# Reordered x steps in an FFN's up pass, and one half of h scaled on GpSimd in its down pass

## The edit

Three functions of the up pass take the x tile's steps ahead of the weight pieces' in a slot: the turn on TensorE (and its place in the order of PSUM buffers), and on ScalarE the copy, the rounding and the normalising of x. For part B of h in the down pass, and for the first tile's B at slot 92, the multiply by the inverses goes from VectorE to GpSimd (ahead of that iteration's issues of attention weights), and ScalarE lowers the result by 2^-64 in an instruction of its own before it rounds. The second FFN's first x tiles are made inside attention in both kernels; the diff does not touch them.

```diff
--- before.py
+++ after.py
@@ -509,13 +509,13 @@
 
     def up_tensor(t):
         for s in range(SLOTS):
-            for i in grids_in(s - 1):
-                t.wait_ge(*at("w_quantised", i))
-                turn0(t, ("w", i), wq[i % 3], 0, WPIECES[i][3] // 128)
             if XSTEP.get(s - 1, -1) >= 0:
                 i = XSTEP[s - 1]
                 t.wait_ge(*at("xq_made0", i))
                 turn0(t, ("x", i), xq0, 0, 8)
+            for i in grids_in(s - 1):
+                t.wait_ge(*at("w_quantised", i))
+                turn0(t, ("w", i), wq[i % 3], 0, WPIECES[i][3] // 128)
             n = s - LEAD
             if 0 <= n < NGU:
                 i, c = GU[n]
@@ -563,9 +563,9 @@
 
         out = []
         for s in range(SLOTS):
-            out += [("w", i) for i in grids_in(s - 1)]
             if XSTEP.get(s - 1, -1) >= 0:
                 out += [("x", XSTEP[s - 1])]
+            out += [("w", i) for i in grids_in(s - 1)]
         return out + [("h", i, q) for i in range(NT) for q in range(3)]
 
     def turn1(t, key, src, s0, n):
@@ -926,9 +926,9 @@
         attention_scalar(s)
         ffn_scalar(s, 1)
 
-    def lower_round(s, x, name, *key):
-
-        s.wait_ge(*at(name + "_scaled", *key))
+    def lower_round(s, x, name, *key, scaled=None):
+
+        s.wait_ge(*at(scaled or name + "_scaled", *key))
         done(s.activation(x, x, AF.Identity, scale=P_M64), name + "_lowered", *key)
         s.wait_ge(*at(name + "_lowered", *key))
         done(s.activation(x.bitcast(I32), x.bitcast(I32), AF.Identity,
@@ -968,8 +968,6 @@
                     s.wait_ge(*at("h_made0", n - 2))
                 done(s.activation(sg0[n % 2][:, 0:mw], psg[n % 2][:, 0:mw], AF.Silu),
                      "silu0", n)
-            for i in grids_in(k - 1):
-                w_out(i)
             if XSTEP.get(k - 1, -1) >= 0:
                 i = XSTEP[k - 1]
                 u = TURN0[("x", i)]
@@ -987,13 +985,18 @@
                         s.wait_ge(*at("xq_made0", i - 2))
                     done(s.activation(xn0[i % 2][:], xin0[i % 4][:], AF.Identity,
                                       bias=r[:, 2:3], scale=r[:, 1:2]), "x_normed0", i)
+            for i in grids_in(k - 1):
+                w_out(i)
             for i in rounds_in(k):
                 lower_round(s, wl[i % 5][:, 0:WPIECES[i][3]], "w", i)
             if k in HSTEP:
                 round_h0(s, *HSTEP[k])
 
     def round_h0(s, k, p):
-        round_bits(s, h_half(k, p), "h0", k, p)
+        if p == "A":
+            round_bits(s, h_half(k, p), "h0", k, p)
+        else:
+            lower_round(s, h_half(k, p), "h0", k, p, scaled="h0B_scaled")
 
     def down_scalar(s):
         for k in range(1, NT + 1):
@@ -1339,9 +1342,9 @@
     def inverse_h0(v, k, p):
         v.wait_ge(*at(f"ld_hin{k % 3}", k))
         if k >= 1:
-            v.wait_ge(*at("h0_scaled", k - 1, p))
-        block_scale(v, "h0", h_half(k, p), HP[p][1] // 16, bmh0, shh0[p][k % 2], ivh0[p],
-                      k, p)
+            v.wait_ge(*at("h0_scaled" if p == "A" else "h0B_scaled", k - 1, p))
+        (block_scale if p == "A" else block_inverse)(
+            v, "h0", h_half(k, p), HP[p][1] // 16, bmh0, shh0[p][k % 2], ivh0[p], k, p)
 
     def grid_h0(v, k, p):
         o, w = HP[p]
@@ -1589,9 +1592,13 @@
         attention_pool(g)
         ffn_pool(g, 1)
 
-    def scale_blocks(g, x, iv, nb, name, *key):
+    def scale_blocks(g, x, iv, nb, name, *key, scaled=None):
         g.wait_ge(*at(name + "_inv", *key))
-        done(g.tensor_tensor(wb(x), wb(x), over16(iv, nb), ALU.mult), name + "_scaled", *key)
+        done(g.tensor_tensor(wb(x), wb(x), over16(iv, nb), ALU.mult),
+             scaled or name + "_scaled", *key)
+
+    def scale_h0(g, k):
+        scale_blocks(g, h_half(k, "B"), ivh0["B"], HP["B"][1] // 16, "h0", k, "B", scaled="h0B_scaled")
 
     def up_pool(g):
         for s in range(SLOTS):
@@ -1606,9 +1613,12 @@
             for i in pieces_in(s):
                 w = WPIECES[i][3]
                 scale_blocks(g, wl[i % 5][:, 0:w], wiv[i % 2], w // 16, "w", i)
+            if HSTEP.get(s) == (0, "B"):
+                scale_h0(g, 0)
 
     def down_pool(g):
         for k in range(1, NT):
+            scale_h0(g, k)
             if k == 3:
                 g.wait_ge(*at("gu0", NGU - 1))
                 g.wait_ge(*at("h_made0", NGU - 1))
```

## The program it belongs to

```python
def fp4_quant_dequant(x):                 # blocks of 16 along the last dim
    scale = max(max|block| / 6, 1e-12)
    return nearest_on_grid(|x / scale|) * sign(x) * scale
def fp4_linear(x, w):
    return einsum('bsk,nk->bsn', fp4_quant_dequant(x), fp4_quant_dequant(w))
def ffn(x):                               # w_gate, w_up [2816, 1024]; w_down [1024, 2816]
    h = silu(fp4_linear(x, w_gate)) * fp4_linear(x, w_up)
    return fp4_linear(h, w_down)
def attention(x):                         # 16 heads of 64, causal, linear (no softmax)
    q, k = lrpe(x @ Wq), lrpe(x @ Wk)     # silu, then rotary
    out = (tril(q @ k.T) @ (x @ Wv)) * sigmoid(x @ Wg1 @ Wg2)
    return layernorm(out, gamma, beta) @ Wo
x = x + 0.5 * ffn(layernorm(x))           # x [8, 2048, 1024] float32
x = x + attention(layernorm(x))
x = x + 0.5 * ffn(layernorm(x))
```

## The kernel as it stood

| | us |
|---|---|
| median of 3 runs | 1620.35 (1616.75 to 1694.99) |
| the profiled execution | 1631.67 |
| its span on the slowest core (core 7) | 1630.1 |
| busy TensorE / VectorE / ScalarE / GpSimd | 1401.2 / 1150.1 / 777.4 / 303.2 |
| the up pass, then its last slots, in the span | 0 to about 476, to about 530 |
| the down pass in the span | about 530 to 742 |

### Profiler output for the unedited kernel

The page is one execution under the profiler, slowest core; times in us unless marked ns, Lnnn a source line. Parts: engine busy times, 40 slices in busy tenths (PEclk is TensorE's granted clock), DMA queues, the critical chain, the costliest instruction groups (busy, mean ns, idle before and its releaser), DMA issues.

```text
span 1630.1 us, 26599 instructions; the slowest of 8 cores (1616.6 to 1630.1 us)
## 1 busy us (share of the span) xinstructions
PE 1401.2 (86%) x8800; PEld 765.6 (47%) x8800; DVE 1150.1 (71%) x1534; ACT 777.4 (48%) x997; POOL 303.2 (19%) x377
## 2 busy tenths in 40 slices
PE   1367889999885887888899999966999999999996
PEld 1133344445553443445566666633554555555553
DVE  7877766888666997964666666655777677677662
ACT  5774554678752443432455555533443343343431
POOL 5442113455520110100221222110000000000000
PEclk9978778899997999999899999998999999999998
DMA  6545324578852799945222211154200100100100
GB/s 201 162 147 163 104 78 159 158 229 254 234 184 83 198 269 278 269 126 195 78 79 79 79 66 40 59 195 167 85 27 27 53 26 27 52 27 27 40 14 26
DMA packets 54934, 194.12 MB, mean 119 GB/s; under 512 B 6608, under 2 KB 8912, under 8 KB 50960
## 3 DMA queue, kind: packets, MB, share of 16 engines
q1 hardware_dynamic: 49968, 183.76, 34.6%
q0 software_dynamic: 4832, 8.65, 3.3%
HBM read 135.50 MB, written 65.54 MB: 123 GB/s over the span
## 4 chain that ended last, share of the span: by engine, by line
PE 65%; DVE 18%; issue 8%; DMA 4%; ACT 4%; DVEq 1%; SPq 0%; POOL 0%; ACTq 0%; POOLq 0%
PE psd L621 9%; PE psg L600 9%; PE psu L600 9%; PE psg L532 6%; PE psd L556 6%; PE psP L688 6%; PE psu L532 6%; PE psP L709 3%; PE psT L506 3%; DMA hin<-s_h 2%; DVE wbm L1239 2%; DVE wq L1257 2%; PE psT L576 2%; DMA wl<-wdown 2%; DVE hq L1257 2%
## 5 line engine op out<-in xcount | busy, mean ns | idle before, releaser
L1594 POOL TENSOR_TENSOR wl<-wl,wiv 128x1024 f32<-128x1024 f32 (+1 forms) x68 | 169.6, 2494 | 204.0 <-DVE wiv L1245 204.0
L532 PE MATMUL psg<-Wcg,xqT 128*128 128x512 bf16 (+1 forms) x768 | 194.0, 402 | 12.6 <-DVE hc L1304 6.8
L532 PE MATMUL psu<-Wcu,xqT 128*128 128x512 bf16 (+1 forms) x768 | 183.5, 386 | 0.0
L600 PE MATMUL psg<-Wg,xqT 128*128 128x512 bf16 (+1 forms) x768 | 168.7, 363 | 4.2 <-DVE hA L1407 2.7
L600 PE MATMUL psu<-Wu,xqT 128*128 128x512 bf16 (+1 forms) x768 | 168.6, 362 | 0.0
L556 PE MATMUL psd<-Wd,hqT 128*128 128x512 bf16 x704 | 164.0, 391 | 0.0
L621 PE MATMUL psd<-Wd,hqT 128*128 128x512 bf16 x704 | 157.0, 383 | 1.4 <-ACT hqT L1065 1.4
L506 PE MATMUL psT<-ident,wq 128*128 128x128 bf16 x528 | 49.0, 247 | 93.9 <-DVE wq L1257 78.3
L532 PEld LDWEIGHTS psg<-Wcg,xqT 128*128 128x128 bf16 x768 | 78.0, 106 | 94.7 <-issue 58.8
L532 PEld LDWEIGHTS psu<-Wcu,xqT 128*128 128x128 bf16 x768 | 79.4, 103 | 90.7 <-issue 44.8
L600 PEld LDWEIGHTS psu<-Wu,xqT 128*128 128x128 bf16 x768 | 75.4, 98 | 77.9 <-issue 1.6
(11 more groups left out here) (136 smaller groups left out, 2508.9 us busy)
## 6 DMA issues: line engine op xcount, KB each, us to landing
hin<-s_h SPq DMA_DIRECT2D x16, 1408.0 KB, 10.6
s_h<-hc SPq DMA_DIRECT2D x80, 256.0 KB, 4.4
xin<-x SPq DMA_DIRECT2D x32, 512.0 KB, 7.2
wl<-wgate SPq DMA_DIRECT2D x22, 512.0 KB, 4.3
wl<-wup SPq DMA_DIRECT2D x22, 512.0 KB, 4.4
wl<-wdown SPq DMA_DIRECT2D x16, 512.0 KB, 4.9
s_x<-xin SPq DMA_DIRECT2D x16, 512.0 KB, 11.3
xl<-s_x SPq DMA_DIRECT2D x16, 512.0 KB, 4.6
```

Source lines behind the costliest of these rows:

```text
L532: m = t.matmul(ps[n % 2][:, 0:mw], xqT0[i][:, kk * 128:(kk + 1) * 128], Wc[w][c % 3][:, kk * mw:(kk + 1) * mw], start=(kk == 0), stop=(kk ...
L600: m = t.matmul(ps[n % 2][:, 0:mw], xT[:, kk * 128:(kk + 1) * 128], z["W" + w][:, DK * m0 + kk * mw:DK * m0 + (kk + 1) * mw], start=(kk == ...
L1594: done(g.tensor_tensor(wb(x), wb(x), over16(iv, nb), ALU.mult), name + "_scaled", *key)
```

## Measured

Run time went down by 1.0%.

The kernel with the change takes 1603.11 us (median; the kernel before, measured with it, 1621.99 us). The medians are 19 us apart; the ratio is 0.9896, with a 95% interval of 0.9851 to 0.9941, or about 17 us less. Medians here also count executions in which one die ran slower throughout; the ratios leave those out. The profiled execution took 1603.86 us, its slowest core (core 5) 1602.3 us.

The account below looks back on a forecast made before the run. VectorE was taken to pace the down pass where transfers keep up, full DMA engines to limit it later. Down pass -11, up pass -9 and slot 92 +3 sum to -17 us, so 1603 us, range 1587 to 1619.

Parts of the forecast that it names:

- -11 us in the down pass: Down pass: moving part B's multiply takes 1.49 us per tile off VectorE for 15 of 16 tiles; 11 us gained.
- -9 us in the up pass: Up pass: x's turn fits into TensorE's idle time; about 6 us over seven rounds, perhaps 3 in the first slots.
- +3 us at slot 92: Slot 92: ScalarE waits for GpSimd and the extra pass, costing about 3 us once on the chain.
- 0.9 us in each of seven rounds: Up pass, tiles 4 to 15: x's 1.06 us turn fits into TensorE's 3.11 us idle time; about 6 us gained.
- the crowded first slots: First slots of the up pass: turning x first gains perhaps 3 us there.
- The wait for the weight piece: Up pass: TensorE's 3.11 us idle time for a weight piece was to stay, even with x first.
- 1.3 us for each of about eight tiles: Down pass: about eight tiles were to give 1.3 us each, from 1.49 us per tile off VectorE.
- half of it or nothing for the rest: Down pass: the other tiles wait for the load of h, giving perhaps half of 1.3 us or nothing.
- The rival: Down pass: B's longer ScalarE path delays copies 2 us or more a tile, TensorE waits; about 1655 us, chance 0.04.

## Looking back

### Why the prediction was right, and where its terms were off

The forecast was 1603 us, from -11 us in the down pass, -9 us in the up pass and +3 us at slot 92, in the up pass's last slots, where part B of the first tile of h is prepared. The measured time is 1603.11 us. The main cause is the sum of two parts of about equal size. Taken alone and compared at like mean granted clock of a core, the x order shortens a core's span by 7.3 us, and part B of h on GpSimd by 8.4 us; both together by 17.3 us. Timed alone they gave ratios of 0.9972 and 0.9912, whose product, 0.9884, is what the whole change gave when it was measured a second time (0.9882) and lies in the interval of the first. By these ratios the parts are less equal, about 5 and 14 us, and their 95% intervals are wide, 1 to 9 us and 9 to 19.

**The up pass was right in kind, and near in size.** The forecast let the turn of x fall into TensorE's 3.11 us wait for a weight piece, 0.9 us in each of seven rounds, and gave 3 us to the crowded first slots. With the x order alone four rounds took 87.2 us in place of 91.9 on one core, 1.2 us less each, the first began 3.3 us earlier, and the first down product came 9.8 us earlier in the profile, where 9 was forecast; at like clock the whole span was 7.3 us shorter. The wait for the weight piece stayed, as said, at 2.55 us; TensorE now waits 1.44 us for x ahead of the turn. Two errors in the 0.9 times seven made up for each other. The trace of the kernel before has the idle time in five rounds (3.12 to 4.61 us on core 1, and none in a sixth), not in seven. And a round gains more than the turn: over five rounds on that core the products start 0.62 us after the weight piece's turn begins in place of 1.53, which is the 0.9 us, and the first eight products then take 3.16 us in place of 3.40.

**The down pass was right in kind, and the size was too large.** The forecast took 1.3 us for each of about eight tiles, and half of it or nothing for the rest, because the others wait for the load of h. The rate of 1.3 us is what the stage gives where no tile waits: with the attention weights' loads moved out of the pass, the change shortened it by 19.0 us (202.2 to 183.2), 1.27 us for each of 15 tiles, while TensorE came near its own limit (43.07 of 45 us busy). With those loads in place it gave 5.4 us in the first measurement and 7.4 us with part B moved alone, in place of 11: VectorE's wait for h rose from 5.9 to 19.5 us, so 13.6 of the 22 us that the change takes off VectorE turned into waiting. The step that was mis-sized is the count of tiles that would be free of that wait: a faster VectorE asks for h sooner, and the loads, which share the DMA engines with the attention weights, did not come sooner (10 us before and 12 to 13 us after, in the median).

**Slot 92 had the wrong sign.** The forecast charged 3 us because ScalarE waits for GpSimd and makes an extra pass there. With part B moved alone that wait is in the trace (6 us ahead of ScalarE's lowering of the first part B), and TensorE's idle time at that point grew from 0.27 to 2.65 us on core 6; but its next wait shrank from 3.24 to 1.06 us, so the products went on as before. Then the first tiles of h are prepared while TensorE mostly waits: from the first turn of h to the first down product it took 16.1 us in place of 19.1 on this core. The 3 us are as much as two of the multiplies of 1.49 us that VectorE no longer makes. The pass began 2.8 us earlier on the mean, not later.

The terms, as the profiles of the parts show them, come to -9.8, -7.4 and -2.8, -20 us in place of the forecast's -17. The total came out near because errors of 4 and 6 us in two terms went in opposite directions. That it came out to the microsecond is luck: when the same kernel was measured again it took 1611 to 1625 us, beside about 1633 for the kernel before.

**The rival was seen, and is small.** It said that the longer path for part B would hold up ScalarE's copies of turned h by 2 us or more a tile. From the start of the multiply to the start of the rounding the path takes 4.88 us in place of 1.59 (3.42 us on GpSimd and 1.27 us of lowering, where VectorE's multiply took 1.49). But TensorE waited for the copies 12 times, for 0.5 us at most, once the attention weights' loads were out of the way.

**What the profile of the first measurement does not show.** Its down products begin 26 us earlier, which the two parts explain only in half. The kernel before was profiled with a granted clock of about 0.8 between 170 and 330 us on most cores, and the kernel after at 1.00 in 230 to 300 us on all. With the low clock a group of eight products takes 2.10 us in place of 1.73. The low clock is no effect of the order: with the x order alone, and with part B moved alone, all eight cores had it, and in a second execution of the whole change six of eight had it and two had not. Such a stretch costs a core 17 to 18 us. How many of the first measurement's timed executions of the kernel before had it is not on record, so how much it moved that ratio stays open; the second measurement, in which most cores of both kernels had it, gives the same ratio within the intervals.

### What to carry to other kernels

Put the steps of a slot in the order in which their inputs are made: an operation whose input is ready early fits into the wait for the late one, and what it is worth is about its own length, 1.2 us a round here for a turn of 1.06, not the length of the wait. Taking work off the pacing engine of a stage that streams its input pays its full rate only while the transfers have room: 19 us without competing loads, 5 to 7 us with them, so the next step in such a stage is the traffic. And compare stages core by core at like granted clock before crediting a change with a stage's gain.

### What the runs showed of the hardware that was not expected

TensorE ran for about 158 us (core 0 of the repeated whole change: from 188 to 346 us) at a granted clock of 0.81, between its two levels of 1.2 and 2.4 GHz: a group of eight products took 2.10 us, against 1.73 us at the full clock and 3.34 us after 3.32 us of idle time (start to start, core 6 of the kernel before, from 482.71 us). On two cores of that execution it came a second time, from about 428 to 588 us. The two cores of a pair (0 and 1, 2 and 3, and so on) had it or lacked it together in the profiled executions, and it ended while the products went on without a gap. The Trainium skill, "TensorE: Matmul & The Clock Gate", Part 1, describes a limit at 13/16 of the full clock that comes once three cores of a die run dense products and holds for as long as the load lasts. The level agrees with the trace (1.73 / 2.10 is 0.82). The condition does not: in the profile of the first measurement of the changed kernel TensorE was busy for 69.6 to 70 of the 70 us from 230 to 300 us on all eight cores, at 1.00, and in the repeat the stretch ended under load.

VectorE's step to the grid and GpSimd's multiply hold each other up. Alone, GpSimd's 1280 columns took 2.37 us (slot 92, with no such step beside it), and 3.42 us in the down pass, where VectorE's step starts first. When GpSimd starts first, VectorE pays. These are timeline lines of the changed kernel (core 6), and then of the kernel before (core 7), the latter once in each order:

```profile
463.27 2.37 POOL L1597 TENSOR_TENSOR hin<-hin,ivh0B 128x1280 f32<-128x1280 f32 x1 [27.75 <-DVE ivh0B L1248]
```

```profile
301.01 1.16 DVE L1257 SCALAR_TENSOR_TENSOR wq<-wl,wsh 128x1024 bf16<-128x1024 bf16 x1
301.23 2.72 POOL L1594 TENSOR_TENSOR wl<-wl,wiv 128x1024 f32<-128x1024 f32 x1 [3.91 <-DVE wiv L1245]
...
304.98 1.93 POOL L1594 TENSOR_TENSOR wl<-wl,wiv 128x1024 f32<-128x1024 f32 x1 [1.03 <-DVE wiv L1245]
305.11 2.88 DVE L1257 SCALAR_TENSOR_TENSOR wq<-wl,wsh 128x1024 bf16<-128x1024 bf16 x1 [0.27 <-ACT wl L934]
```

The step takes 1.16 us when it begins ahead of GpSimd, and 2.88 us when it begins 0.13 us after; GpSimd's multiply takes 2.72 and 1.93 us. The Trainium skill, "SBUF — State Buffer", section "Who interferes with whom", says that a VectorE instruction with two SBUF inputs contends with a GpSimd instruction that reads SBUF, and that the order of issue decides who blocks. The trace agrees. In the down pass the change is on the good side of it: VectorE's step on part B stays at 1.43 us.
